# Five tiles of every eight chunks picked on chip from two float32r parts, instead of one of every two from three bfloat16 parts

**Profile.** One profiled execution on the slowest core, in us unless ns is written; L12 is line 12 of the kernel. 1 busy time (PEld: TensorE's weight loads), 2 busy tenths in 40 slices (PEclk: granted clock), 3 DMA queues, 4 the chain that ended last, 5 costly groups with the idle time before them and its releaser, 6 DMA issues. The chain is left out here.

```text
span 3906.6 us, 77034 instructions
## 1 busy us (share of the span) xinstructions
PE 3581.8 (92%) x17882; PEld 2342.9 (60%) x17883; DVE 2628.7 (67%) x5368; ACT 899.4 (23%) x2109; POOL 2857.9 (73%) x3029
## 2 busy tenths in 40 slices
PE   5999899899999998999986999999999999999998
PEld 4656555565555655565554666666666666666665
DVE  3776666666666666666657776776767767667665
ACT  1122122121221221221223222222222222222222
POOL 3777777777777777777746777777777777777775
PEclk7989899998899889899987999999999999999999
DMA  8545444344443444444422333333333333333333
GB/s 260 153 140 152 137 110 107 103 111 106 111 110 99 111 111 107 106 107 107 112 77 73 102 99 94 98 95 97 98 94 99 95 98 99 95 98 98 94 96 86
DMA packets 336334, 424.34 MB, mean 109 GB/s; under 512 B 69584, under 2 KB 255904, under 8 KB 336032
## 3 DMA queue, kind: packets, MB, share of 16 engines
q0 software_dynamic: 145376, 249.86, 26.7%
q1 hardware_dynamic: 163312, 135.71, 11.6%
q10 hardware_dynamic: 27600, 38.33, 2.9%
HBM read 338.58 MB, written 85.03 MB: 108 GB/s over the span
## 5 line engine op out<-in xcount | busy, mean ns | idle before, releaser
L562 POOL DMA_INDIRECT gathered<-src_table,edge_src x1563 | 1477.9, 946 | 512.1 <-issue 473.4
L562 POOL DMA_INDIRECT gathered<-x_table,edge_src x1451 | 1373.0, 946 | 491.3 <-issue 440.8
L680 PE MATMUL window<-product,spread 128*128 128x320 f32 x3150 | 1025.0, 483 | 4.4 <-DVE spread L1021 3.3
L680 PEld LDWEIGHTS window<-product,spread 128*128 128x128 f32 x3150 | 648.5, 212 | 460.3 <-issue 249.0
L999 DVE TENSOR_TENSOR product<-w_banks,gathered 128x256 f32<-128x256 f32 (+1 forms) x896 | 344.1, 384 | 333.2 <-DMA gathered<-src_table,edge_src 314.6
L740 PE MATMUL fetch_bank_even<-row_parts,match 128*128 128x480 bf16 x2695 | 564.5, 367 | 0.4
L740 PE MATMUL fetch_bank_odd<-row_parts,match 128*128 128x480 bf16 x2695 | 563.8, 366 | 0.0
L662 PE MATMUL w_banks<-fc,hidden 64*128 64x192 f32 x3136 | 390.8, 352 | 159.2 <-DVE spread L1021 135.6
L680 PE MATMUL window<-gathered,spread 128*128 128x160 f32 x2924 | 451.1, 306 | 74.0 <-DMA gathered<-x_table,edge_src 38.8
L680 PEld LDWEIGHTS window<-gathered,spread 128*128 128x128 f32 x2924 | 418.7, 193 | 136.2 <-issue 110.1
L1004 DVE TENSOR_TENSOR product<-w_banks,gathered 128x192 f32<-128x192 f32 x1568 | 489.6, 348 | 0.0
(11 more groups left out here) (144 smaller groups left out, 2395.8 us busy)
## 6 DMA issues: line engine op xcount, KB each, us to landing
slab<-total SPq DMA_DIRECT2D x452, 80.0 KB
total<-slab SPq DMA_DIRECT2D x450, 80.0 KB
sums<-total SPq DMA_DIRECT2D x98, 320.0 KB
gathered<-src_table,edge_src POOLq DMA_INDIRECT x1563
gathered<-x_table,edge_src POOLq DMA_INDIRECT x1451
total<-zeros ACTq DMA_DIRECT2D x55, 320.0 KB
total<-zeros SPq DMA_DIRECT2D x45, 320.0 KB
radial<-in_radial ACTq DMA_DIRECT2D x224, 32.0 KB
```

The source lines that it names most:

```text
L562: pool.indirect_dma_start(place, None, table, bass.IndirectOffsetOnAxis(keep["src"][0:rows, t:t + 1], axis=0),).then_inc(rows_in[h], 16)
L680: mm = pe.matmul(window[:, 0:width], spread[:, h % 2, k, :], row, start=(k == 0), stop=row is rows[-1][1])
```

**Starting point.**

| what | value |
|---|---|
| median of two runs | 3910.59 us |
| the profiled execution | 3908.42 us, span 3906.6 us |
| busy, PE / PEld / DVE / ACT / POOL | 3581.8 / 2342.9 / 2628.7 / 899.4 / 2857.9 us |
| chain that ended last, by engine | POOL 32%, issue 11%, PE 3%, ACT 1% |
| gathers of layer one | 1563, busy 1477.9 us, idle before them 512.1 us |
| gathers of layer two into `gathered` | 1451, busy 1373.0 us, idle before them 491.3 us |

**Task.**

```python
ss, vv = s[src], v[src]                                  # a row of 160 float32 for each edge
out0 = C0 * (ss * e0 @ W1 + dot(vv, e1) * INV3 @ W2)
out1 = C1 * (p3 + p4 + p5)                               # other products of ss, vv, e0, e1
m_agg = segment_sum(concat([out0, out1]), dst, n)
x = layernorm(x + x + relu(linear(m_agg)))
```

**Change tried.** Both matrices of the on-chip pick become float32r, and the node rows are kept in two parts (`PARTS`): ScalarE's copy as float32r, and the rest, which VectorE subtracts. Picked are the last tiles of the chunks whose number modulo 8 is 0, 2, 4, 5 or 7, from chunk 4 to chunk 222: 137 tiles. A pick's 49 blocks are cut into pieces by a table of eight steps; some steps hold pieces of two picks. ScalarE copies the high part straight into the gathered ring three chunks ahead, VectorE adds the low part to it there, and the window takes seven products in every chunk. The loop body of the second layer holds 16 chunks instead of 4, and ScalarE runs a square root once before its loop.

```diff
-HALVES = 2
-FETCHES = (NCH - RING) // HALVES
-PIECES = [0, (NT + 1) // 2, NT]
-PIECE_BLOCKS = PIECES[1]
+FETCHED_AT = (0, 2, 4, 5, 7)
+SPAN_CHUNKS = 8
+LAPS = 4
+AHEAD = 3
+STEP_PIECES = [((0, 0, 27),), ((0, 27, NT), (1, 0, 20)), ((1, 20, NT),), ((2, 0, 27),), ((2, 27, NT), (3, 0, 20)),
+               ((3, 20, NT),), ((4, 0, 25),), ((4, 25, NT),)]
...
+PARTS = 2
...
-            row_parts = sb("row_parts", [P, NT, 3, D], BF16)
-            part_rest = sb("part_rest", [P, NG, G, D])
-            fetched_rows = sb("fetched_rows", [P, HALVES, 3, D])
+            row_parts = sb("row_parts", [P, NT, PARTS, D], FP32R)
...
-            match = sb("match", [P, 2, PIECE_BLOCKS, P], BF16)
+            match = sb("match", [P, 2, PIECE_BLOCKS, P], FP32R)
...
+            laps = 1 if weighted else LAPS
+            runs = NCH // (laps * RING)
+            with eng.Fori(0, runs - 1) as j:
+                for p in range(laps * RING):
+                    step(j * (laps * RING) + p, j * laps + p // RING, p % RING, j, p)
...
+            return not weighted and k == FETCHED_TILE and RING <= c < NCH - 1 and c % SPAN_CHUNKS in FETCHED_AT
...
+        def pieces_of(j, p):
+
+            span, step = divmod(p, SPAN_CHUNKS)
+            at = span * SPAN_PIECES + sum(len(pieces) for pieces in STEP_PIECES[:step])
+            for k, (f, lo, hi) in enumerate(STEP_PIECES[step]):
+                f += span * SPAN_FETCHES
+                fetch = j * BODY_FETCHES + f
+                if not (isinstance(fetch, int) and fetch >= FETCHED):
+                    yield fetch, f, lo, hi, j * BODY_PIECES + (at + k), at + k
...
-                if not weighted and h % HALVES == 0:
-                    rows[FETCHED_TILE:] = [(FETCHED_TILE, fetched_rows[:, h // HALVES, part, :]) for part in range(3)]
...
+            def fetch_pieces(j, p):
+                for fetch, f, lo, hi, piece, at in pieces_of(j, p):
+                    if lo == 0:
+                        pe.wait_ge(fetch_copied, fetch + 1)
+                    pe.wait_ge(match_made, piece + 1)
+                    if lo == 0:
+                        spread_names(fetch + 1, (f + 1) % 2)
+                    for b in range(lo, hi):
+                        mm = pe.matmul(fetch_banks[f % 2][:, 0:PARTS * D], match[:, at % 2, b - lo, :],
+                                       row_parts[:, b, :, :].rearrange("p a f -> p (a f)"),
+                                       start=(b == 0), stop=(b == NT - 1))
+                    mm.then_inc(match_used, 1)
...
+                    for fetch, f, lo, hi, piece, at in pieces_of(j, p):
+                        if hi == NT:
+                            act.wait_ge(names_spread, fetch + 2)
+                            copy_name(fetch + 2)
+                            act.wait_ge(match_used, piece + 3)
+                            nc.scalar.copy(gathered[:, (p + AHEAD) % RING, FETCHED_TILE, :],
+                                           fetch_banks[f % 2][:, 0:D]).then_inc(high_copied, 1)
...
+                nc.scalar.activation(norm[:, 1:2], keep["zeros"][:, 0:1], ACT.Sqrt)
...
+            def join_parts(j, p):
+                for fetch, f, lo, hi, piece, at in pieces_of(j, p):
+                    if hi == NT:
+                        place = gathered[:, (p + AHEAD) % RING, FETCHED_TILE, :]
+                        dve.wait_ge(high_copied, fetch + 1)
+                        nc.vector.tensor_tensor(place, fetch_banks[f % 2][:, D:PARTS * D], place,
+                                                ALU.add).then_inc(fetch_copied, 1)
+
+            def step(c, i, h, j, p):
+                if not weighted and p:
+                    join_parts(j, p - 1)
...
+                if not weighted and not is_last(c, 1):
+                    match_pieces(j + (p + 1) // BODY_STEPS, (p + 1) % BODY_STEPS)
+                if not weighted and p == BODY_STEPS - 1:
+                    join_parts(j, p)
+
+            def match_pieces(j, p):
+                for fetch, f, lo, hi, piece, at in pieces_of(j, p):
+                    n = hi - lo
+                    dve.wait_ge(names_spread, fetch + 1)
+                    dve.wait_ge(match_used, piece + 1)
+                    nc.vector.tensor_tensor(
+                        match[:, at % 2, 0:n, :], name_banks[f % 2][:, 0:P].unsqueeze(1).broadcast_to([P, n, P]),
+                        node_ids[:, lo:hi].unsqueeze(2).broadcast_to([P, n, P]),
+                        ALU.is_equal).then_inc(match_made, 1)
```

More of the change, by code:

```diff
@@ L25 @@
 I32 = mybir.dt.int32
-BF16 = mybir.dt.bfloat16
+FP32R = mybir.dt.float32r
 AX = mybir.AxisListType
@@ L70 @@
 FETCHED_TILE = CH - 1
-HALVES = 2
-FETCHES = (NCH - RING) // HALVES
-PIECES = [0, (NT + 1) // 2, NT]
-PIECE_BLOCKS = PIECES[1]
+FETCHED_AT = (0, 2, 4, 5, 7)
[4 more added lines that the diff above has]
+               ((3, 20, NT),), ((4, 0, 25),), ((4, 25, NT),)]
+PIECE_BLOCKS = max(hi - lo for pieces in STEP_PIECES for _, lo, hi in pieces)
+SPAN_FETCHES = len(FETCHED_AT)
+SPAN_PIECES = sum(len(pieces) for pieces in STEP_PIECES)
+BODY_STEPS = LAPS * RING
+BODY_FETCHES = SPAN_FETCHES * BODY_STEPS // SPAN_CHUNKS
+BODY_PIECES = SPAN_PIECES * BODY_STEPS // SPAN_CHUNKS
+FETCH_CHUNKS = [step + AHEAD for step, pieces in enumerate(STEP_PIECES) for _, _, hi in pieces if hi == NT]
+FETCHED = sum(c % SPAN_CHUNKS in FETCHED_AT for c in range(RING, NCH - 1))
+FETCH_RUNS = [len(range(c, NCH - 1, SPAN_CHUNKS)) for c in FETCH_CHUNKS]
+assert sorted(c % SPAN_CHUNKS for c in FETCH_CHUNKS) == list(FETCHED_AT)
+assert NCH % BODY_STEPS == 0 and BODY_FETCHES % 2 == 0 and SPAN_PIECES % 2 == 0 and sum(FETCH_RUNS) == FETCHED
+PARTS = 2
 ROW = NY * D
@@ L413, in sum_over_edges @@
             late_chosen = chosen
-            names = sb("fetched_names", [P, FETCHES + 2])
-            row_parts = sb("row_parts", [P, NT, 3, D], BF16)
-            part_rest = sb("part_rest", [P, NG, G, D])
-            fetched_rows = sb("fetched_rows", [P, HALVES, 3, D])
+            names = sb("fetched_names", [P, (FETCHED // SPAN_FETCHES + 1) * SPAN_FETCHES])
+            row_parts = sb("row_parts", [P, NT, PARTS, D], FP32R)
             name_columns = sb("name_columns", [P, P])
@@ L469, in sum_over_edges @@
         fetch_copied = sem("fetch_copied")
+        high_copied = sem("high_copied")
         block = ctx.enter_context(nc.Block())
@@ L509, in over_chunks @@
         def over_chunks(eng, step):
[L511 to L515, removed]
+            laps = 1 if weighted else LAPS
[3 more added lines that the diff above has]
+                    step(j * (laps * RING) + p, j * laps + p // RING, p % RING, j, p)
+            for p in range(laps * RING):
+                step((runs - 1) * laps * RING + p, (runs - 1) * laps + p // RING, p % RING, runs - 1, p)
         def is_last(c, ahead):
@@ L529, in bounds, with slot_fetches @@
             return lo, hi
-        def rows_landed(c, i, h):
-            if isinstance(c, int) and c == NCH - 1:
-                return 16 * ((lap(i, h, RING) - 1) * CH + REAL_TILES - (NCH - 1) * CH)
-            if not weighted and h % HALVES == 0:
[L536 to L540, removed]
-        def is_fetched(c, k):
-            return not weighted and k == FETCHED_TILE and c % HALVES == 0 and c >= RING
+        def slot_fetches(h, p):
+            return sum(c % RING == h and c % SPAN_CHUNKS in FETCHED_AT for c in range(p))
@@ new lines, in rows_landed @@
+        def rows_landed(c, i, h, j=0, p=0):
+            if weighted:
+                if isinstance(c, int) and c == NCH - 1:
+                    return 16 * ((lap(i, h, RING) - 1) * CH + REAL_TILES - (NCH - 1) * CH)
+                return lap(i, h, RING) * (16 * CH)
+            if isinstance(c, int) and c == NCH - 1:
+                before = sum(is_fetched(b, FETCHED_TILE) for b in range(h, NCH - 1, RING))
+                return 16 * ((lap(i, h, RING) - 1) * CH + REAL_TILES - (NCH - 1) * CH - before)
+            in_body = LAPS * CH - slot_fetches(h, BODY_STEPS)
+            in_step = (p // RING + 1) * CH - slot_fetches(h, p + 1) + (h in FETCHED_AT)
+            return j * (16 * in_body) + 16 * in_step
@@ new lines, in is_fetched, with takes_parts @@
+        def is_fetched(c, k):
+            return not weighted and k == FETCHED_TILE and RING <= c < NCH - 1 and c % SPAN_CHUNKS in FETCHED_AT
+        def takes_parts(c, p):
+            return p % SPAN_CHUNKS in FETCHED_AT and not (isinstance(c, int) and c == NCH - 1)
+        def pieces_of(j, p):
[6 more added lines that the diff above has]
+                    yield fetch, f, lo, hi, j * BODY_PIECES + (at + k), at + k
@@ L545, in _, with copies_until @@
+        def copies_until(j, p):
+            back = p - AHEAD
+            span, step = divmod(back, SPAN_CHUNKS)
+            done = [f for f, _, hi in STEP_PIECES[step] if hi == NT]
+            return j * BODY_FETCHES + (span * SPAN_FETCHES + done[0] + 3)
         @block.gpsimd
@@ L558, in _ @@
                         continue
```

(44 more changed lines are left out.)

**Forecast.** The prediction took GpSimd's indirect gathers, 1.25 us apart in the second pass over the edges, to bound the kernel. From 3910.6 us, minus 34 for 27 gathers, plus 6 lost to VectorE waits, it forecast about 3883 us, range 3866 to 3930.

**After the run.** Faster: a run takes 0.9% less time than it did.

The kernel after takes 3873.64 us (median of two runs, 3873.38 to 3873.90) against 3910.59 us before: a ratio of 0.991, 95% interval 0.9893 to 0.9926, so about 37 us less, and 35.3 us less by the spans of the two profiled executions (3906.6 and 3871.3 us). That lies within 2%, in the range of 3866 to 3930 us, and 9 us under the predicted 3883 us.

A forecast was written before the change was run, and what follows sets the result against it.

The forecast's parts named there:

- GpSimd sets the pace, and 27 gathers fewer are worth 34 us: Second pass over the edges: gathers stand 1.25 us apart, waiting for almost nothing; 27 leave GpSimd's queue, saving 34 us.
- TensorE has room: Second pass, TensorE: picks fall from 41.0 to 35.5 us per eight chunks, window products by 2.5; about 8 us of room.
- VectorE is full and 6 us come back as waits: Second pass, VectorE: 11.7 us of added load per eight chunks against 11.6 us of window waits; 6 us lost.
- The slower end, float32r at the float32 rate: Picks on TensorE: passes at 289 ns take 1,940 us instead of 1,127, time near 4,600 us; slower by over 2%: 0.13.

**Why the time fell by 37 us, and where the prediction missed.**

The cause is the number of gathers in GpSimd's queue: 27 fewer at 1.25 us each are 33.8 us, of the 35.3 us between the two profiled spans. It is shown from both sides. With the 27 gathers issued again into a tile that nobody reads, and all else as after the change, the kernel took 3907.8 us against 3909.4 us of the kernel before on the same chip. With 28 gathers taken out of the kernel before, and its old picks kept, it took 3874.0 us against 3909.4, 1.27 us for each gather.

**GpSimd sets the pace, and 27 gathers fewer are worth 34 us: right.** Gathers stand 1.25 us apart in both traces, and in 1700 us there are 1361 before and 1360 after.

**TensorE has room: right in kind, the term was mis-sized.** The prediction put a float32r pass of 320 columns at 145 ns, from the 209 ns of a bfloat16 pass of 480 columns (scaled by columns alone these are 139 ns; the rest it did not work out). The pass took 159 ns in the mean, 39.0 us for the five picks of eight chunks instead of 35.5. So TensorE was relieved of 4.5 us per eight chunks and not of the 8 us forecast; its idle time went from 2.0 us in 65.0 to 5.7 us in 63.8 (1700 - 1548.4 = 151.6 us of 1700). That was still enough. With the passes widened to 480 columns, 223 ns each, TensorE was 99% busy (1690.5 of 1700 us), GpSimd waited 250 us in 1700 for chunks to be summed, and the kernel took 4137.8 us. Picking five tiles of eight chunks with three bfloat16 parts would need 209 ns a pass, 245 x 50 ns = 12 us more per eight chunks than float32r, over the 5.7 us there are; that is an estimate from these rows and was not run.

**VectorE is full and 6 us come back as waits: wrong.** Nothing came back: GpSimd's waits for VectorE are 14 of 0.3 us, as short as its issue gaps. The term that failed is VectorE's room. The prediction counted only its waits for windows as free, 11.6 us per eight chunks against 11.7 us of new work and shorter pace. These waits were indeed used up, from 304 to 12.7 us in 1700, but that did not make the engine full: it is busy 1410 of 1700 us, 83%. The 6 us had no working either, as 0.1 us more than the room in each of 28 times eight chunks makes 3 us. Loaded with another add of 0.69 us per chunk that reads one operand from PSUM, VectorE reached 1514 us and the kernel lost about 29 us (3903.0 us), 1.05 us per eight chunks for 8 x 0.69 = 5.5 us of work: there were between 4 and 5 us of room left. Much of it was idle time that the profile calls issue and the prediction had not counted as room: in front of the matches it went from 45.0 to 2.0 us in 1700, in front of the first operation of the normalisation from 42.2 to 9.2, once the engine was pressed. The lesson of the miss is that "issue" idle before an engine that is ahead is partly slack.

**The slower end, float32r at the float32 rate: did not happen.** A float32 product of 160 columns shows as two records of 153 ns; a float32r product of 320 columns is one of 159 ns. At 289 ns TensorE would by the prediction's estimate have set a time near 4600 us.

What the prediction left out is small: 0.9 us less from the end of the last gather to the end of the span. The forecast of 3883 us came within 9 us although the step on VectorE missed, because its 6 us were small beside the 34 us of the gathers.

**What to carry to other kernels.**

When one engine issues at a fixed interval and waits for nobody, count its instructions: the time is that count times the interval, and work moved elsewhere is free until another engine fills up. How near an engine is to that can't be read from its waits for others alone, since idle time called issue may be slack too. Test the count by putting the instructions back alone and taking them out alone, before crediting the faster arithmetic that came with them. Here the faster arithmetic only decides how many gathers can be replaced before TensorE or VectorE becomes the bound.

**What the runs showed of the hardware that was not expected.**

**An add with both operands in SBUF holds a gather that begins during it.** With an add of 0.69 us per chunk on VectorE, both operands in SBUF, the 145 gathers that began during an add took 1.18 us in the mean and up to 1.46, the others 0.95, and the mean of all went from 946 to 971 ns. With the first operand read from PSUM, and the same 0.69 us, the mean was 946 ns again. The normalisation's own add of 0.33 us, both operands in SBUF, shows the same in small: in the run with the operand from PSUM, 25 gathers began during it and took 0.98 us in the mean, up to 1.09. The join that the change adds reads its low part from PSUM, and the gathers kept their 946 ns. The Trainium skill, page "SBUF — State Buffer", section "Who interferes with whom", says that a VectorE instruction with two SBUF inputs contends with a GpSimd instruction that reads SBUF, and that one with at most one SBUF input doesn't, outside the two-port modes; these two runs agree, 971 against 946 ns. The same section infers that descriptor generation isn't stalled by such an operation; here indirect gathers, which take their row numbers from a tile in SBUF, were held, and the measurement decides. Which part of a gather was held is not shown.

**A float32r pass of 480 columns takes little longer than a bfloat16 one.** It took 223 ns and the bfloat16 pass 209 ns in the mean, both at a granted clock of 1.00, the 2.4 GHz level. Part of a mean is what a run of passes pays once. Two runs of float32r passes in the timeline of the kernel after (320 columns), then two in that of the kernel with passes of 480:

```profile
2601.37 3.18 PE L775 MATMUL fetch_bank_odd<-row_parts,match 128*128 128x320 f32 x20
...
2607.54 4.52 PE L775 MATMUL fetch_bank_odd<-row_parts,match 128*128 128x320 f32 x29
```

```profile
2126.22 4.59 PE L776 MATMUL fetch_bank_odd<-row_parts,match 128*128 128x480 f32 x20
...
2132.44 6.48 PE L776 MATMUL fetch_bank_odd<-row_parts,match 128*128 128x480 f32 x29
```

Nine passes more cost 1.34 and 1.89 us, about 150 and 210 ns each. So of the 14 ns by which the pass of 320 columns was longer than forecast, most is by this estimate not the pass itself.

**Float32r weights load more slowly than bfloat16 ones.** A load of the kernel before, to set beside the 191 ns in the mean of the kernel after and the 188 ns with passes of 480 columns:

```profile
L740 PEld LDWEIGHTS fetch_bank_odd<-row_parts,match 128*128 128x128 bf16 x2573 | 251.6, 98 | 250.1
```

The Trainium skill, page "TensorE: Matmul & The Clock Gate", section "Weight-path perf modes — Fast Weight Load (FWL) and DoubleRow", says that the fast weight load is on only when there are 128 weights and the type isn't FP32; the longer loads, 191 against 98 ns, agree.
